# Merging small tables into one, issuing the first strip first, fewer fillers in round zero, and a folded normalisation

**Profile.** How to read it: one execution, slowest core, us unless ns; L and a number is a source line. 1 busy time by engine, 2 the same in 40 slices (tenths; PEclk the granted TensorE clock), 3 DMA queues, 4 the chain that set the end, 5 groups by cost and what they waited for, 6 DMA issues and landing times.

```text
span 428.8 us, 9635 instructions; the slowest of 8 cores (424.0 to 428.8 us)
## 1 busy us (share of the span) xinstructions
PE 313.7 (73%) x3880; PEld 191.9 (45%) x3880; DVE 242.6 (57%) x741; ACT 226.5 (53%) x349; POOL 44.0 (10%) x55
## 2 busy tenths in 40 slices
PE   0259969897888899999899999999999867700000
PEld 0013424443444334344238888877777655500000
DVE  2434764665744576653756666678999687730000
ACT  4242545542426976785424666427999978840000
POOL 1000001000040000000000000003333333000000
PEclk9998989999999899999999999998999999955555
DMA  7999999999999999999999999917999999999997
GB/s 205 320 331 335 328 332 337 336 291 333 333 339 337 339 305 320 326 306 329 328 299 283 340 342 342 339 41 302 370 345 339 262 311 341 352 368 352 354 351 250
DMA packets 20700, 136.06 MB, mean 317 GB/s; under 512 B 2480, under 2 KB 3760, under 8 KB 5296
## 3 DMA queue, kind: packets, MB, share of 16 engines
q1 hardware_dynamic: 20656, 135.46, 95.0%
HBM read 101.90 MB, written 33.55 MB: 316 GB/s over the span
## 4 chain that ended last, share of the span: by engine, by line
PE 50%; DMA 17%; issue 5%; DVE 5%; ACTq 5%; ACT 3%; SPq 3%; DVEq 0%
PE ps L781 22%; DMA slots<-x_own 13%; PE ps L826 8%; PE ps L816 8%; PE ps L899 6%; ACTq L692 5%; DMA slots<-x_ref 4%; SPq L478 3%; PE ps L892 2%; DVE slots L1482 2%; PE ps L774 2%; ACT pairs L681 2%; PE ps L1045 1%; ACT slots L691 1%; DVE slots L1141 1%
## 5 line engine op out<-in xcount | busy, mean ns | idle before, releaser
L781 PE MATMUL ps<-slots 64*32 64x512 f32 (+1 forms) x1792 | 117.7, 645 | 36.4 <-DMA slots<-x_ref 18.9
L1141 DVE SCALAR_TENSOR_TENSOR slots<-slots,wd 128x512 f32<-128x512 f32 x88 | 60.6, 753 | 60.5 <-ACT slots L582 60.5
L1482 DVE SCALAR_TENSOR_TENSOR slots<-ps,scale,slots 128x1024 f32<-128x1024 f32 (+1 forms) x63 | 76.0, 1260 | 13.7 <-DMA slots<-x_own 10.5
L781 PEld LDWEIGHTS ps<-slots 64*32 64x32 f32 x1792 | 35.4, 109 | 86.5 <-issue 85.6
L1045 PE MATMUL ps<-interp,pairs 128*128 128x256 f32 x256 | 63.8, 392 | 13.0 <-DVE slots L1482 10.4
L691 ACT ACTIVATE slots<-slots,shift 128x2048 f32<-128x2048 f32 x30 | 59.9, 1997 | 7.4 <-DVE slots L1482 7.2
L1045 PEld LDWEIGHTS ps<-interp,pairs 128*128 128x128 f32 x256 | 46.4, 191 | 25.0 <-issue 14.3
L582 ACT ACTIVATE slots<-slots,wd 128x512 f32<-128x512 f32 x40 | 28.6, 763 | 29.9 <-DMA slots<-x_ref 23.4
L548 POOL TENSOR_TENSOR interp<-cst 128x1024 f32<-128x1024 f32 x16 | 30.3, 1897 | 137.0 <-PE ps L1045 136.8
L592 ACT ACTIVATE slots<-slots 128x2048 f32<-128x2048 f32 (+2 forms) x24 | 39.1, 1630 | 2.4 <-issue 0.4
L826 PE MATMUL ps<-conv,cst 128*128 128x256 f32 (+1 forms) x164 | 37.8, 373 | 0.0
(11 more groups left out here) (199 smaller groups left out, 286.2 us busy)
## 6 DMA issues: line engine op xcount, KB each, us to landing
slots<-x_ref SPq DMA_DIRECT2D x16, 2048.0 KB, 26.7
slots<-x_own SPq DMA_DIRECT2D x16, 2048.0 KB, 18.1
slots<-x_own SPq DMA_DIRECT2D x27, 1024.0 KB, 30.4
out<-slots SPq DMA_DIRECT2D x27, 1024.0 KB, 32.0
slots<-x_own SPq DMA_DIRECT2D x4, 960.0 KB, 15.0
out<-slots SPq DMA_DIRECT2D x3, 960.0 KB, 4.4
late_slot<-x_own SPq DMA_DIRECT2D x1, 1024.0 KB, 6.1
out<-late_slot SPq DMA_DIRECT2D x1, 1024.0 KB, 33.6
```

The lines of the kernel that those rows point to most:

```text
L781: mm = pe.matmul(dst[:, :, 1:] if kx == 0 else dst, taps[rows_, 2 * t + i, tap, :], tap_input(g, i, ky, kx)[rows_], start=n == 0, stop=last)
L1141: dve.scalar_tensor_tensor(so_far, tap_input(g, i, ky, kx), wd[:, 2 * t + i, k:k + 1], so_far, ALU.mult, ALU.add).then_inc(tap_done, 1)
L1482: m = dve.scalar_tensor_tensor(dst, up[:, at], scale[:, 2 * t + i:2 * t + i + 1], dst, ALU.mult, ALU.add)
```

**Timings so far.**

- time, median of 3: 430.46 us (429.92 to 432.49)
- profiled execution: 430.57 us, span of its slowest core 428.8 us
- spans of the cores: 424.0 to 428.8 us
- granted TensorE clock, mean: 0.917 to 0.925
- busy: PE, DVE, ACT, POOL: 313.7, 242.6, 226.5, 44.0 us
- DMA: 136.06 MB in 20700 packets, 317 GB/s on average, 333 GB/s in a typical slice of the strips
- packets under 512 B: 2480
- DMA rate in the slice from 278.7 to 289.4 us: 41 GB/s
- output stage: from the first store at 289.8 us to the end

**Reference program.**

```python
def layer0(sx, w_down, w_conv, w_up):               # sx: 8 x 512 x 128 x 128, float32
    x = depthwise_pair_conv3x3(sx, w_down, stride=2) # 8 x 256 x 64 x 64
    labels = kmeans_labels(normalised(x[0]))         # K = 8, 10 rounds, channels as points; image 0 only
    slabel = labels_sorted_by_std_of_cluster_mean
    v5 = cluster_means_of_channels(x, slabel)        # 8 x 8 x 4096, per image
    mu, var = gmm_fit(v5)                            # 2 components, 10 EM rounds
    y = sigmoid(einsum(mu_sorted_by_var, w_conv))
    pre_up = y[:, slabel] * x + x
    up = repeat(pre_up, 2, axis=1) * w_up
    return bilinear_up_x2(up) + sx

def layer1(x, w_guide, w_fuse, gamma, beta, mean, var):
    y = relu6(w_guide @ x.mean(axis=(2, 3)))
    y = w_fuse @ y
    y = relu6((y - mean) * rsqrt(var + 1e-5) * gamma + beta)
    return x + y[:, :, None, None]
```

**Change tried.**

`w_down`, `w_conv`, `w_up` and the four vectors of the normalisation become columns of the table of constants. The first strip is issued ahead of every table; the selection matrix and `w_down` follow in one transfer. The two 128-column matrices A0 and A1 at the end of the table are loaded behind all strips, with a semaphore of their own. In round zero of the mixture `keep_clock` gets 1 in place of 5 (in units of 128 columns). The normalisation `(v - mean) * a + beta` becomes `v * a + base`, with `base = beta - mean * a` worked out by VectorE in rounds seven to nine. The first update of the output is split into halves around the squeeze.

```diff
-WARM_START = 10, 3, 5
+WARM_START = 10, 3, 1
...
-C_SEL = C_PREF + K
+C_WD = C_PREF + K
+C_SEL = C_WD + 2 * TILES * 9
...
-C_A0 = C_PICK + K
+C_WC = C_PICK + K
+C_WU = C_WC + N * N
+C_BN = C_WU + TILES * 2
+C_A0 = C_BN + 4 * TILES * 2
...
-            sp.dma_start(wd[:, :, :], w_down).then_inc(tables_in, 16)
-            sp.dma_start(cst[:, C_SEL:C_SEL + G], consts[:, C_SEL:C_SEL + G]).then_inc(tables_in, 16)
             for g in range(XBUF):
                 load_strip(g)
+                if g == 0:
+                    sp.dma_start(cst[:, C_WD:C_SIGNED], consts[:, C_WD:C_SIGNED]).then_inc(tables_in, 16)
                 if g == 1:
-                    sp.dma_start(cst[:, 0:C_SEL], consts[:, 0:C_SEL]).then_inc(ident_in, 16)
-            sp.dma_start(cst[:, C_SIGNED:], consts[:, C_SIGNED:]).then_inc(setup_in, 16)
-            for tile, src in ((wc[:, :], w_conv), (wu[:, :, :], w_up),
-                              (bnp[:, :, :], bn)):
-                sp.dma_start(tile, src).then_inc(setup_in, 16)
+                    sp.dma_start(cst[:, 0:C_WD], consts[:, 0:C_WD]).then_inc(ident_in, 16)
+            sp.dma_start(cst[:, C_SIGNED:C_A0], consts[:, C_SIGNED:C_A0]).then_inc(setup_in, 16)
             for g in range(XBUF, BOTH):
                 load_strip(g)
+            sp.dma_start(cst[:, C_A0:], consts[:, C_A0:]).then_inc(over_strips_in, 16)
...
                 pe.wait_ge(start_ready, 1)
+                pe.wait_ge(over_strips_in, 16)
...
                 if e == 4:
+                    dve.wait_ge(bn_root, 1)
+                    recip(inv_std[:, :], inv_std[:, :])
...
                 if e == 7:
-                    dve.wait_ge(bn_root, 1)
-                    recip(inv_std[:, :], inv_std[:, :])
+                    dve.tensor_tensor(affine[:, :], inv_std[:, :], bnp[:, 0, :], ALU.mult).then_inc(affine_done, 1)
                 if e == 8:
-                    dve.tensor_tensor(affine[:, :], inv_std[:, :], bnp[:, 0, :], ALU.mult)
+                    dve.wait_ge(affine_done, 1)
+                    dve.tensor_tensor(centre[:, :], affine[:, :], bnp[:, 2, :], ALU.mult).then_inc(affine_done, 1)
+                if e == 9:
+                    dve.wait_ge(affine_done, 2)
+                    dve.tensor_tensor(base[:, :], bnp[:, 1, :], centre[:, :], ALU.subtract).then_inc(affine_done, 1)
...
             def excite():
-                add_up(0, 0, 0)
+                add_up(0, 0, 0, 0, 2)
                 dve.wait_ge(squeeze_ps, 1)
...
-                add_up(0, 0, 1, 0, 2)
+                add_up(0, 0, 0, 1, 2)
                 dve.wait_ge(excite_ps, 1)
-                tt(excited[:, :], ps[:, PS_MORE, MO_OUT:MO_OUT + 2 * TILES], bnp[:, 2, :], ALU.subtract)
-                tt(excited[:, :], excited[:, :], affine[:, :], ALU.mult)
-                tt(excited[:, :], excited[:, :], bnp[:, 1, :], ALU.add)
+                dve.wait_ge(affine_done, 3)
+                tt(excited[:, :], ps[:, PS_MORE, MO_OUT:MO_OUT + 2 * TILES], affine[:, :], ALU.mult)
+                tt(excited[:, :], excited[:, :], base[:, :], ALU.add)
                 dve.tensor_scalar(shift[:, :], excited[:, :], 0.0, 6.0, ALU.max, ALU.min).then_inc(params, 1)
-                add_up(0, 0, 1, 1, 2)
+                add_up(0, 0, 1)
```

More of the change, by code:

```diff
@@ L151, in shape_constants, with build @@
     return c
-def build(nc, x_ref, x_own, w_down, w_conv, w_up, w_guide, w_guide_x, w_fuse, bn, consts, out):
+def build(nc, x_ref, x_own, w_guide, w_guide_x, w_fuse, consts, out):
     with ExitStack() as ctx:
@@ L196, in build @@
         short_ones = sb("short_ones", [P, P], BF16)
-        wd = sb("wd", [P, 2 * TILES, 9])
-        wc = sb("wc", [P, N * N])
-        wu = sb("wu", [P, TILES, 2])
+        wd = cst[:, C_WD:C_WD + 2 * TILES * 9].rearrange("p (k n) -> p k n", k=2 * TILES)
+        wc = cst[:, C_WC:C_WC + N * N]
+        wu = cst[:, C_WU:C_WU + TILES * 2].rearrange("p (t i) -> p t i", t=TILES)
+        bnp = cst[:, C_BN:C_BN + 4 * TILES * 2].rearrange("p (v n) -> p v n", v=4)
         late_slot = sb("late_slot", [P, SLOT])
@@ L203, in build @@
                              for n in range(4))
-        bnp = sb("bnp", [P, 4, TILES * 2])
         inv_std = sb("inv_std", [P, TILES * 2])
@@ L261, in build @@
         affine = sb("affine", [P, TILES * 2])
+        centre = sb("centre", [P, TILES * 2])
+        base = sb("base", [P, TILES * 2])
         excited = sb("excited", [P, TILES * 2])
@@ L282, in build @@
         setup_in = sem("setup_in")
+        over_strips_in = sem("over_strips_in")
         weights_in = sem("weights_in")
@@ L354, in build @@
         excite_ps = sem("excite_ps")
+        affine_done = sem("affine_done")
         params = sem("params")
@@ L358, in build @@
         assert EM_ITERS > SUMMED and min(SUMMED_FROM) > 0
-        TABLE_DMAS, SETUP_DMAS, WEIGHT_DMAS = 2, 4, 3
+        WEIGHT_DMAS = 3
         strips = [x.rearrange("(t i c) (s r) w -> t c i s (r w)", t=TILES, i=2, r=XR) for x in (x_ref, x_own)]
@@ L559, in _ @@
                 if g == STEPS:
-                    pool.wait_ge(setup_in, 16 * SETUP_DMAS)
+                    pool.wait_ge(setup_in, 16)
                     interpolation(0)
@@ L567, in _ @@
         def _(act):
-            act.wait_ge(tables_in, 16 * TABLE_DMAS)
+            act.wait_ge(tables_in, 16)
             diagonals(act, 1)
@@ L1120, in recip @@
                 settle(dve.reciprocal(out_, a))
-            dve.wait_ge(tables_in, 16 * TABLE_DMAS)
+            dve.wait_ge(tables_in, 16)
             diagonals(dve, 0)
@@ L1494, in _ @@
             reference_image()
-            dve.wait_ge(setup_in, 16 * SETUP_DMAS)
+            dve.wait_ge(setup_in, 16)
             dve.tensor_scalar(inv_std[:, :], bnp[:, 3, :], BN_EPS, None, ALU.add).then_inc(bn_var, 1)
@@ L1533 @@
     x = np.asarray(x)
-    everywhere = {"x_ref": x[0], "w_down": w_down, "w_conv": w_conv, "w_up": w_up, "w_guide": w_guide,
-                  "w_guide_x": w_guide_x, "w_fuse": w_fuse, "bn": bn, "consts": shape_constants()}
+    consts = shape_constants()
+    for at, v in ((C_WD, w_down), (C_WC, w_conv), (C_WU, w_up), (C_BN, bn)):
+        v = v.reshape(P, -1)
+        consts[:, at:at + v.shape[1]] = v
+    everywhere = {"x_ref": x[0], "w_guide": w_guide, "w_guide_x": w_guide_x, "w_fuse": w_fuse, "consts": consts}
     everywhere = {k: np.ascontiguousarray(v) for k, v in everywhere.items()}
```

**Estimate beforehand.** Loads up to the last strip, then serial mixture and gates, bound it, gains adding one for one; 1.3 + 0.4 + 0.9 + 0.85 + 0.35 = 3.8 us gives 426.7 us from 430.46, range 424.8 to 429.4.

**Outcome.** New time over old: 0.9954, so close to no change.

Over 17 executions of each kernel the median went from 431.59 to 429.75 us; the ratio is 0.9954, with a 95% interval of 0.994 to 0.9968. That is 2.0 us gained (1.4 to 2.6) where 3.8 were forecast. The ratio leaves out the executions in which a die ran at a lower clock and took some per cent longer (451.01 and 439.07 us before, 453.74 us changed). 429.75 us lies above the range, but 1.1 us of it is the start: the forecast counted from 430.46, a median of three, and on that start the ratio gives 428.5 us, inside the range. What missed is the gain.

A forecast was written before the change was run, and what follows sets the result against it.

The forecast's parts named there:

- the load term: Loads before the last strip: earlier start, two matrices moved behind the strips, three transfers gone; 2.6 us in all.
- 1.3 us for the start: Start of the loads: strip 0 moves up 0.91 us, one table fewer lies ahead of strip 1; estimated 1.3 us.
- the two matrices moved behind the strips: Bytes before the last strip: two 128-column matrices, 131 KB, go behind the strips; 0.4 us at 333 GB/s.
- three vanished transfers: Before the last strip: three small transfers vanish; 0.9 us, an estimate and the softest term.
- the fillers of round zero as a plain 0.85 us: Round zero: fillers hold TensorE to 230.4 us after the responsibilities; one short filler left saves 0.85 us.
- way to slower: Mixture rounds: fewer fillers lower the granted clock, costing over 8 us, about 435 us; slower by over 1% given 0.06.
- The late tables: Start: tap tables come later, but ScalarE's diagonals need 4.13 us and are ready near 15 us, before strip 1.
- the fold and the split update: Excitation: one operation and its wait, 0.2 us, and the split update ahead of the squeeze; 0.35 us together.
- The new small operations of VectorE: Rounds seven to nine of the mixture: the new small operations hide behind TensorE.
- One for one to the end: Whole kernel: what loads gain before 213.8 us and what the serial piece loses reaches the end one for one.

**Why the prediction was wrong: the loads gave less, and the shortened stream of TensorE stalls in round seven.**

The change merges small tables, issues the first strip first, cuts five filler units of TensorE to one in round zero and folds a normalisation. The forecast was 3.8 us less (426.7 us from 430.46); measured are 2.0 us (ratio 0.9954, 0.994 to 0.9968). The direction was right, and two steps of the sum failed. The main cause of the shortfall is the load term, 1.55 us where 2.6 were added; the second is a stall of TensorE in round seven, which the cut of the fillers brings with it and which takes back about as much as the cut gains.

**What made the kernel faster.** The new order and the merging of the loads. With them alone the kernel before runs at 0.9964 of its time (0.9948 to 0.9979), 1.55 us less; the whole change gains 2.0.

**First failed step: the size of the load term.** The forecast added 1.3 us for the start, 0.4 us for the two matrices moved behind the strips and 0.9 us for three vanished transfers, 2.6 us in all. Measured on one chip, TensorE starts 0.6 to 0.75 us earlier, not 1.3. The first strip is issued 0.91 us earlier and used 1.4 to 1.5 us earlier, but half of that is gone at strip 1, whose arrival starts TensorE; a table now stands between the two strips. The other two terms were somewhat high: the gap between the uses of strips 5 and 6 shrinks from 7.4 to 6.3 us (6.6 with the fillers split), 0.8 to 1.1 us where 1.3 were forecast. At 333 GB/s the 131 KB explain 0.4 us of it; the rest comes with the three small transfers and 432 packets under 512 B. The Trainium skill, DMA: Bandwidth & Descriptors, section Bandwidth, says that transfers under 64 KB are dominated by their descriptors, and these numbers are in line with it. At the last strip 1.4 to 1.8 us are left.

**Second failed step: the fillers of round zero as a plain 0.85 us.** Round zero did lose them: the filler behind the turned rows takes 0.49 us where it was 1.35, and where no stall follows, the ten rounds take 50.1 us instead of 51.0. But with that one number changed in the kernel before, the time stays the same, 0.9999 (0.9985 to 1.0014), where 0.85 us would be 0.998. What takes the gain back is a stall of TensorE in round seven. The instructions come in transfers of 16 KB; in the kernel before the last one ahead of the sums of round seven begins 3.4 to 4.5 us before them, on 16 cores of two profiles. With fewer matmuls in the stream the same place comes at another point of the round, the transfer begins 1.2 to 2.5 us before the sums, and TensorE stands after the 20th of 32 products, waiting for nothing that the profile shows. This was on 19 of 24 cores of the three profiles with the shortened stream, for 0.07 to 0.5 us and once for 1.27, and on none of 56 cores of the seven profiles with another. The later the transfer began, the longer the stall: from the start of the transfer to the sums, plus the stall, is 2.1 to 2.45 us on all 19. Issuing two of the 256-column fillers ahead of the mixture as four of 128 columns adds back two calls and no column: the transfer is at 4.0 us again, and no core stalls. Next to a kernel with the change but all five fillers, on one chip, that one is 1.26 us shorter on the mean core (0.8 to 1.7): without the stall the term of 0.85 us is there, and more. Why four matmul records fewer shift the transfer by 2 us against the sums is not shown.

The Trainium skill, Runtime: NRT & Kernel Launch, section Instruction fetch mechanics, says that each sequencer streams its instructions in 16 KiB blocks through a DMA queue of its own and that crossing a block is mostly hidden. The page of the profile agrees with the size (31 transfers, 0.51 MB) and in the kernel before the transfer is hidden in these sums; here it is not when it begins about 2 us ahead. That the stall is the wait for this transfer is inferred from the times, as no view says which engine's instructions it brings; they are about 255 of TensorE's records apart.

**What comes with the stall.** It stands among 2 us of narrow products. On three of the 19 cores with a stall the granted clock went from 1.00 to 0.50 (2.4 to 1.2 GHz) 1.3 to 1.9 us behind it, for 3.4 to 6.8 us, and the ten rounds took 52.2 to 53.7 us instead of about 50.3. None of the 61 cores without a stall fell there. That the stall causes the fall is likely but not shown: the longest one, 1.27 us, brought none. In both profiles of the changed kernel the slowest core, the one that is timed, was one that had fallen: 428.2 and 428.0 us, with medians of 425.3 and 425.9. The forecast had such a fall as its way to slower, put down to fewer fillers in the rounds, on all cores and for all rounds, at over 8 us. It came on few cores, once, from round seven on, seven rounds behind the fillers that were cut. What the stall and the falls cost in the time of the whole kernel is about 0.7 us: with the fillers split the ratio is 0.9936 (0.9912 to 0.996) on one chip and 0.9948 (0.9927 to 0.9969) on another, the changed kernel has 0.9954 and 0.9964. The intervals of the ratios overlap, but over all cores of one chip the changed kernel is 0.5 us behind the split one on the mean core (0.1 to 0.9) and 0.8 us on the slowest (0 to 1.7). Whether the narrow products alone would let the clock fall wasn't told apart: the variant that moved 16 of them to round five had no stall either.

**What held.** The late tables cost nothing: the diagonals end at 15.6 us and strip 1 is used at 18.45. From the last round to the first store the fold and the split update save 0.4 us (6.4 to 6.0 us from the ordering of the components to the first store), where 0.35 were forecast. At the end of the kernel they don't show: with the loads, the fold and the split update the ratio is 0.9962, with the loads alone 0.9964. The new small operations of VectorE show no cost; with the fillers split, the rounds take 50.1 us on every core.

**One for one to the end** was rough. The first store came 2.4 us earlier in the changed kernel and 3.25 us with the fillers split, the median span 1.5 and 2.95 us. The output stage took 137.9 to 138.3 us in the medians of the three profiles with the old excitation and all fillers, and 138.4 to 139.1 us in six of the other seven (137.9 in the last), so part of an earlier first store may be given back there; what would do that is not settled.

**What to carry to other kernels.**

Taking instructions out of a long unrolled stream can move later instruction transfers against the work, as it did here by 2 us, so a cut in one round can cost in a round far behind it: after such a cut look through the whole stage, on all cores, for idle time that ends with "issue" and was not there before, and try the same columns in another number of instructions. With the slowest of eight cores as the metric, a rare fall of the clock on one core counts, though not in full: it cost that core 2 to 3.5 us and, with the stalls, the kernel about 0.7, as the slowest core is 2 us behind the mean without any fall. So compare the cores one by one and not the page of the slowest alone, and use the spans of all of them where the time of the slowest doesn't resolve a difference. Size the gain of an earlier first transfer by when the consumer starts, not by when the transfer is issued.

**What was not expected of the hardware.**

A stall of TensorE with no instruction of the program to wait for, always after the 20th of 32 products in the same round, when the last 16 KB instruction transfer began about 2 us earlier; with 3.4 us or more of distance it never came, on 56 cores. Transfer to sums plus stall is nearly constant, 2.1 to 2.45 us. A change of four matmul records in 3880 switches it on and off. And the clock: about 0.25 us of idle in the middle of narrow products was followed, 1.3 to 1.9 us later, by a fall to 1.2 GHz on 3 of 19 cores with a stall, each costing that core 2 to 3.5 us.
